# Gate logits of token tiles 4 to 7 computed earlier, and routed results handled in three pieces, in a four-layer graph and mixture-of-experts kernel

### Which function is being tuned?

```python
def _L3_ffn_ref(x, Wr, W1, b1, W2, b2):
    logits = xf @ Wr                                   # (1354, 8)
    probs = jax.nn.softmax(logits / TEMPERATURE, axis=-1)
    topk_vals, topk_idx = jax.lax.top_k(probs, TOPK)   # TOPK = 2
    topk_vals = topk_vals / jnp.sum(topk_vals, axis=-1, keepdims=True)
    ...
    for e in range(E):                                 # 8 experts, hidden width 1024
        h = jax.nn.gelu(xf @ W1[e] + b1[e])
        out = out + w[:, e:e + 1] * (h @ W2[e] + b2[e])

x = x + _L0_gnn_ref(_layernorm(x), adj, ...)
x = x + _L0_ffn_ref(_layernorm(x), ...)     # routed, "f0"
x = x + _L1_gnn_ref(_layernorm(x), adj)
x = x + _L1_ffn_ref(_layernorm(x), ...)     # routed, "f1", and two shared experts "da" and "dz"
x = x + _L2_gnn_ref(_layernorm(x), adj, ...)
x = x + _L2_ffn_ref(_layernorm(x), ...)     # Mamba scan, then two dense experts "f2"
x = x + _L3_gnn_ref(_layernorm(x), adj, adj, ...)
x = x + _L3_ffn_ref(_layernorm(x), ...)     # routed, "f3"
```

### What was edited?

The gate logits of tiles 4 to 7 are issued right after those of tiles 0 to 3, before TensorE waits for the second group's layer norm. The results of each routed layer are loaded, added and, at the end, sent out by the three chunks of tiles in place of the two groups. The layer norm keeps its two groups.

```diff
--- before.py
+++ after.py
@@ -410,7 +410,7 @@
         xb_hi = sem("xb_hi")
         xb_split = sem("xb_split")
         z_out = [sem(f"z_out{s}") for s in range(YB)]
-        z_in = [sem(f"z_in{g}") for g in range(2)]
+        z_in = [sem(f"z_in{c}") for c in range(NC)]
         z_added = sem("z_added")
         bias_in = sem("bias_in")
         h_done = sem("h_done")
@@ -529,11 +529,11 @@
                 sp.wait_ge(h_split, PAIR0[stage_] + NB * FB[stage_] // 2)
                 for n in range(YB):
                     sp.wait_ge(z_out[n], DMA * len(range(n, UNIT0[stage_] + NU, YB)))
-                for g in (0, 1):
-                    t = slice(GROUPS[g][0], GROUPS[g][-1] + 1)
+                for c in range(NC):
+                    t = slice(CHUNK_T[c][0], CHUNK_T[c][-1] + 1)
                     for r, dst in ((0, z0), (1, z1[stage_])):
                         rows_ = zd[stage_][r * TOKENS:(r + 1) * TOKENS, :].rearrange("(t p) d -> p t d", p=P)
-                        sp.dma_start(dst[:, t, 0:D], rows_[:, t, :]).then_inc(z_in[g], DMA)
+                        sp.dma_start(dst[:, t, 0:D], rows_[:, t, :]).then_inc(z_in[c], DMA)
 
             store_rows("f0", xn)
             load_blocks("f0", lambda: None)
@@ -564,12 +564,12 @@
             load_blocks("f3", lambda: sp.wait_ge(y_used, Y_BANKS + Y0["t_f3"]))
             load_rows("f3")
 
-            sp.wait_ge(z_added, 2 * ROUTE["f3"] + 1)
-            sp.dma_start(out[0:2 * TPC * P, :].rearrange("(t p) d -> p t d", p=P), x[:, 0:2 * TPC, :]).then_inc(out_done, DMA)
-            sp.wait_ge(z_added, 2 * ROUTE["f3"] + 2)
-            sp.dma_start(out[2 * TPC * P:(NT - 1) * P, :].rearrange("(t p) d -> p t d", p=P), x[:, 2 * TPC:NT - 1, :]).then_inc(out_done, DMA)
+            for c in range(NC):
+                sp.wait_ge(z_added, NC * ROUTE["f3"] + c + 1)
+                t0, t1 = CHUNK_T[c][0], min(CHUNK_T[c][-1] + 1, NT - 1)
+                sp.dma_start(out[t0 * P:t1 * P, :].rearrange("(t p) d -> p t d", p=P), x[:, t0:t1, :]).then_inc(out_done, DMA)
             sp.dma_start(out[(NT - 1) * P:N, :], x[0:LAST, NT - 1, :]).then_inc(out_done, DMA)
-            sp.wait_ge(out_done, 3 * DMA)
+            sp.wait_ge(out_done, (NC + 1) * DMA)
 
 
         @block.gpsimd
@@ -718,12 +718,13 @@
                             i += 1
                     if gates_of and g == 0:
 
-                        pe.wait_ge(h_used, H_BANKS + H0[stage] + KD)
-                        gate_logits(gates_of, range(TPC))
+                        for c in chunks:
+                            pe.wait_ge(h_used, H_BANKS + H0[stage] + KD * (c + 1))
+                            gate_logits(gates_of, CHUNK_T[c])
 
                 pe.wait_ge(h_used, H_BANKS + i)
                 if gates_of:
-                    gate_logits(gates_of, range(TPC, NT))
+                    gate_logits(gates_of, GROUPS[1])
 
             def gate_logits(stage, tiles):
                 g = ROUTE[stage]
@@ -1636,14 +1637,14 @@
                 for h in range(UW[NB - 1]):
                     output(NB - 1, h)
 
-            def combine(stage_, g):
-
-                dve.wait_ge(z_in[g], 2 * DMA * (ROUTE[stage_] + 1))
+            def combine(stage_, c):
+
+                dve.wait_ge(z_in[c], 2 * DMA * (ROUTE[stage_] + 1))
                 if stage_ == "f1":
 
                     dve.wait_ge(y_used, Y_BANKS + Y0["dz"] + TPC)
                 for r, z in ((0, z0), (1, z1[stage_])):
-                    for t in GROUPS[g]:
+                    for t in CHUNK_T[c]:
                         last = stt(x[0:rows(t), t, :], z[0:rows(t), t, 0:D], gsel[0:rows(t), r, t:t + 1], x[0:rows(t), t, :],
                                    ALU.mult, ALU.add)
                     own(last)
@@ -1651,8 +1652,9 @@
 
             def combine_and_normalise(stage_):
                 combine(stage_, 0)
+                combine(stage_, 1)
                 ln_stats(x, 0)
-                combine(stage_, 1)
+                combine(stage_, 2)
                 ln_apply(x, xn, 0)
                 ln_stats(x, 1)
                 ln_apply(x, xn, 1)
@@ -1854,7 +1856,12 @@
             blocks("f1")
             for i in range(PIECES["dz"]):
                 weights_lo("dz", 0, i)
-            dense("dz", 1.0, {1: lambda: combine("f1", 0), 2: lambda: combine("f1", 1)}, normalise_x)
+
+            def first_results():
+                combine("f1", 0)
+                combine("f1", 1)
+
+            dense("dz", 1.0, {1: first_results, 2: lambda: combine("f1", 2)}, normalise_x)
 
             dve.wait_ge(gk_in, DMA)
             own(tt(g2k[:, 0], g2k[:, 0], g2k[:, 1], ALU.add))
@@ -2097,8 +2104,8 @@
                 weights_lo("f3", 0, i)
             block_input_lo("f3", 0)
             blocks("f3")
-            combine("f3", 0)
-            combine("f3", 1)
+            for c in range(NC):
+                combine("f3", c)
 
 
 DSP_W = P + 2 * NU + 1 + SLOTS + 2 * NB + PER_E + 8 * NT + 4
```

### What did one profiled run look like?

One profiled execution on the slowest core, in us unless ns is written; L12 is line 12 of the kernel. 1 busy time (PEld: TensorE's weight loads), 2 busy tenths in 40 slices (PEclk: granted clock), 3 DMA queues, 4 the chain that ended last, 5 costly groups with the idle time before them and its releaser, 6 DMA issues.

```text
span 1711.1 us, 21920 instructions
## 1 busy us (share of the span) xinstructions
PE 1352.6 (79%) x7950; PEld 977.6 (57%) x7950; DVE 1246.8 (73%) x1886; ACT 781.9 (46%) x1410; POOL 606.4 (35%) x388
## 2 busy tenths in 40 slices
PE   3792875698899999798928979798797999379993
PEld 3682654574788876585403333333566777368873
DVE  7655667856489975667499999999555556658885
ACT  2012664025468864322575656564342112258771
POOL 1002553000277750000027979888000000056762
PEclk8795897798999999898958989899899999589997
DMA  6013675011478870110000000000400000348883
GB/s 231 1 43 117 205 228 191 34 59 32 139 242 297 276 240 21 56 41 1 0 0 0 1 1 0 1 1 0 181 23 19 1 0 0 116 164 284 297 276 120
DMA packets 70728, 168.51 MB, mean 98 GB/s; under 512 B 16226, under 2 KB 37852, under 8 KB 70108
## 3 DMA queue, kind: packets, MB, share of 16 engines
q1 hardware_dynamic: 60716, 132.24, 23.1%
q0 software_dynamic: 9904, 34.87, 5.9%
HBM read 149.96 MB, written 17.12 MB: 98 GB/s over the span
## 4 chain that ended last, share of the span: by engine, by line
DVE 36%; PE 36%; DMA 10%; issue 8%; ACT 7%; SPq 2%; POOL 1%; DVEq 0%; ACTq 0%; POOLq 0%
PE psY L872 12%; DVE work L1956 10%; PE psY L836 4%; PE psH L821 4%; DVE wparts L1470 3%; PE psY L794 3%; DMA stage<-in_w 3%; PE psY L884 3%; PE psH L778 3%; DMA adjT<-in_w 2%; ACT xn L1163 2%; DVE work L1951 2%; DVE work L1604 2%; DVE work L1938 2%; DVE x L1647 2%
## 5 line engine op out<-in xcount | busy, mean ns | idle before, releaser
L794 PE MATMUL psY<-wparts,work 128*128 128x256 f16 x1740 | 205.9, 279 | 33.7 <-DVE wparts L1470 27.3
L778 PE MATMUL psH<-V,wparts 128*128 128x256 f16 (+1 forms) x2160 | 211.9, 258 | 23.5 <-DVE wparts L1470 14.9
L1956 DVE TENSOR_TENSOR_SCAN work<-psM,carry,work 128x452 f32<-128x452 f32 x192 | 207.0, 1137 | 10.1 <-ACT psM L1342 9.9
L685 POOL TENSOR_TENSOR work<-work,wparts 128x904 f32<-128x904 f32 x96 | 201.8, 2102 | 35.4 <-DVE work L1956 31.4
L778 PEld LDWEIGHTS psH<-V,wparts 128*128 128x128 f16 x2160 | 181.6, 100 | 48.5 <-DVE wparts L1470 17.1
L794 PEld LDWEIGHTS psY<-wparts,work 128*128 128x128 f16 x1740 | 171.7, 100 | 61.7 <-DVE wparts L1470 37.6
L1015 PE MATMUL psH<-work,ident 128*128 128x452 f32 x384 | 176.6, 587 | 35.7 <-POOL work L685 22.2
L1342 ACT ACTIVATE psM<-adjT,mA 128x452 f32<-128x452 f32 x192 | 123.1, 641 | 109.2 <-DVE work L1956 109.1
L601 POOL DMA_INDIRECT V<-xd_f,gi x32 | 40.7, 1271 | 343.8 <-DVEq L1589 333.3
L1015 PEld LDWEIGHTS psH<-work,ident 128*128 128x128 f32 x384 | 68.5, 197 | 141.4 <-issue 71.5
L1163 ACT ACTIVATE xn<-psH,b 128x256 f32<-128x256 f32 (+1 forms) x360 | 134.5, 463 | 2.8 <-PE psH L778 2.7
(11 more groups left out here) (300 smaller groups left out, 2372.1 us busy)
## 6 DMA issues: line engine op xcount, KB each, us to landing
stage<-in_w SPq DMA_DIRECT2D x72, 512.0 KB, 7.3
adjT<-in_w SPq DMA_DIRECT2D x54, 512.0 KB, 7.6
xT<-in_w SPq DMA_DIRECT2D x24, 512.0 KB, 7.3
work<-in_w SPq DMA_DIRECT2D x24, 512.0 KB, 7.3
wparts<-in_w SPq DMA_DIRECT2D x18, 512.0 KB, 7.3
adjT<-in_adj SPq DMA_DIRECT2D x11, 677.0 KB, 16.4
adjT<-in_adj POOLq DMA_DIRECT2D x1, 7447.0 KB, 21.5
tmp<-in_b SPq DMA_DIRECT2D x30, 128.0 KB, 4.7
```

The costliest lines, as they stand in the source:

```text
L685: nc.gpsimd.tensor_tensor(hC[k % 2][:, b, :], hS[k % 2][:, b, :], Cs[k % 4].rearrange("p (o n) -> p o n", o=1).broadcast_to([P, 2, MW]), A ...
L778: last = nc.tensor.matmul(psH[i % H_BANKS][:, f % 2 * w:(f % 2 + 1) * w], wp[fb][:, ws, 0, wq, (kk * fb + f) * P:(kk * fb + f + 1) * P], x ...
L794: last = nc.tensor.matmul(psY[y % Y_BANKS][:, 0:D], hB[fb][s][hq][:, f, h * P:(h + 1) * P], wp[fb][:, ws, 1, wq, f * D:(f + 1) * D], start ...
L1956: nc.vector.tensor_tensor_scan(hS[k % 2][:, d, :], psA[s % 2][:, 0:MW], dBx[k % 2][:, d, :], carry[:, n * DB + d:n * DB + d + 1], ALU.mult ...
```

### How fast was the old version?

| measured | value |
| --- | --- |
| median of 3 runs | 1707.71 us (1702.6 to 1707.84) |
| the profiled execution, its own time | 1712.9 us |
| its span | 1711.1 us |
| TensorE matmul busy | 1352.6 us (79%) |
| VectorE busy | 1246.8 us (73%) |
| ScalarE busy | 781.9 us (46%) |
| GpSimd busy | 606.4 us (35%) |
| mean granted TensorE clock | 0.893 |
| chain that ended last, by engine | VectorE 36%, TensorE 36%, DMA 10% |

### What happened to the run time?

New time over old: 0.9958, so close to no change.

The kernel after takes 1699.49 us (median of 7 runs, 1697.35 to 1700.69), the kernel before 1706.56 us (7 runs, 1702.6 to 1707.84). The ratio is 0.9958, with a 95% interval of 0.9946 to 0.9969: 7.1 us less, where 9.3 us were forecast.

A forecast was written before the change was run, and what follows sets the result against it. It took the kernel, where changed, as one serial chain from logits through ranking, loads and gathers to added results; 2.3 + 1.55 + 0.2 + 2.6 + 2.8 - 0.1 = 9.3 us off 1707.7 gives 1698.4 us, range 1693.5 to 1704.

The forecast's parts named there:

- The logits ahead of the first routed layer: Before the first routed layer, moving four tiles' logits shortens the last piece by 3.5 us, delays transposes 1.2 us: gain 2.3 us.
- The logits ahead of the last routed layer: Before the last routed layer, with no idle time in the middle, moved logits gain 3.5 - 1.95 = 1.55 us.
- the prediction's slower case: Moved logits at clock 0.50, first piece landing no earlier, shifted stages at lower clock: 1713 us; slower given chance 0.04.
- The logits ahead of the second routed layer: Before the second routed layer, VectorE is held up by loaded weights, then by ranking; gain only 0.2 us.
- The results of the first routed layer: After the first routed layer, the smaller first piece lands 2.7 us earlier, less 0.1 us for a wait: 2.6 us kept.
- The end: At the kernel's end, the first piece lands some 2.9 us earlier, so the last store is issued 2.8 us earlier.
- the landing of the first piece: Two 512 KB transfers should land 6.1 us after issue, when the first 1024 KB transfer alone had landed.
- The results of the second routed layer: In the second routed layer the results landed long before, so the change loses 0.1 us.

### Why was the prediction right or wrong?

The main cause of the measured 7.1 us is that VectorE no longer waits for two transfers of 1024 KB before it adds the first routed results, but for two of 512 KB. At the end of the kernel its first add came 5.3 us after the first load was issued, in place of 9.1 us, and the stretch from that issue to the end shrank from 23.8 to 20.0 us; after the first routed layer the same stretch shrank from 24.6 to 21.8 us. With loads and stores in three pieces, but VectorE waiting for the first two, both gains were gone (23.4 and 24.65 us) and the ratio rose from 0.9958 to 0.9982. The earlier logits ahead of the first routed layer add 2.2 us.

Point by point, for what the prediction put into its sum of 9.3 us (six terms, the last a loss of 0.1 us):

- **The logits ahead of the first routed layer, 2.3 us: right.** The time from the first transpose to the copy of the logits fell from 12.24 us (in both kernels with the old order) to between 9.70 and 10.66 us in six kernels with the new order, 2.2 us on average. Some 1.6 us of it are the cheaper clock, not filled idle time: the moved tiles' logits cost 3.74 - 1.95 = 1.8 us in the middle, at a granted clock of 1.00, and took 6.14 - 2.73 = 3.4 us off the end, at 0.50. The rest, some 0.6 us, fits the time in which TensorE had waited for the second group's layer norm.
- **The logits ahead of the last routed layer, 1.55 us: the step that failed.** It priced the logits of the four moved tiles at 1.95 us in their new place, on the ground that the granted clock was 1.00 there in the one profile at hand. In the changed kernel it was 0.50 there, and all eight tiles took 7.0 us, the moved four half of that. The clock was 0.50 in five later profiles of seven, in both orders of the work. At 0.50 the old order took 15.72 and 15.73 us and the new one 15.71 to 15.72 us: the same instructions at the same price, in another order, and no idle time to fill, as the second group's layer norm was ready 0.3 us after the logits began (1455.88 against 1455.60). Where the high clock did reach the middle, the old order took 13.49 us and the new one 12.89 and 12.91 us: 0.6 us gained, not 1.55, as the clock fell before the moved logits ended (0.89 over all eight tiles, 4.2 us for them) and the second group's transposes then took 1.52 us in place of 0.85. The low clock came as the prediction's slower case had it, though only in this stretch, and it brought no loss against an old order at the same clock. The two profiles set side by side show a loss of 2.2 us here (13.49 to 15.72). The kernel with the three pieces and the old order has it too (15.72), so it is the clock's and not the moved logits'. Whether the change brings that clock about through its three pieces stays open. The high clock came in all three kernels in which VectorE adds in two groups throughout, one of them the whole change but for these adds (12.91), and the low clock in all five that add the first and last layer's results in three pieces. In the first three TensorE idled 4.89 us ahead of the first transposes, in four of the five 4.52 us. If the pieces do it, the change loses some 1.9 us here (15.72 - 13.49, less 4.89 - 4.52). Each kernel was profiled once, and the totals can't tell.
- **The logits ahead of the second routed layer, 0.2 us: open.** The time from transpose to the first reading of the logits was 14.67 and 14.91 us in the old order and 14.48 to 14.78 us in the new one. What it brings is within 0.3 us.
- **The results of the first routed layer, 2.6 us: right in size** (2.8 us), by two errors that cancel. The adds began 5.5 us after the issue in place of 8.6, 3.1 us earlier, where 2.7 were forecast (and 8.6 less the landing of 6.1 us that it used is 2.5), and the two further passes cost 0.36 us where 0.1 was allowed.
- **The end, 2.8 us: right in kind, too small by 1.0 us.** The term that was mis-sized is the landing of the first piece: it was set at 6.1 us, as the first of the two 1024 KB transfers, and measured 5.3 us, as its two halves of 512 KB are under way together from the start. That gives 3.8 us (9.1 less 5.3); the passes take 0.36 us more (9.63 against 9.27 us), and what follows the last add 0.37 us less (5.05 against 5.42). By the Trainium skill's page "DMA: Bandwidth & Descriptors", section "Anatomy of one DMA — SWDGE (gpsimd) path", a transfer on GpSimd's path costs about 2.0 us and its bytes at 436 GB/s; for the first piece's 1.05 MB that is an estimated 4.4 us. The loads here are SyncE's, and there are two in a piece. The trace agrees with the form, a fixed part that halving does not halve (5.3 us is more than half of 9.1), and has 5.3 us.
- **The results of the second routed layer, a loss of 0.1 us: too small.** It cost 1.2 us on average (0.4 to 1.7). There the results had long landed, and VectorE's adds stand ahead of its split of float32 values into float16 parts, which TensorE's last matmuls need. Four passes over four tiles in place of two over eight took 7.13 us in place of 6.70, up to VectorE's next instruction, with a wait of 0.21 us among them; TensorE idled 4.55 us in place of 4.12. That is 0.4 us of the loss. The rest came with the clock: TensorE's last matmuls took 15.6 to 16.2 us in three of four such kernels, at a granted clock of 0.71 in their first 8.4 us in the changed kernel, where it was 0.80 before. In the fourth, at 0.80, they took 14.9 us as before, and the loss was 0.4 us. With the two groups put back in this layer alone the stretch took 30.17 us, as before.

If the clock ahead of the last layer is not the change's doing, the terms as measured are 2.2 + 0 to 0.6 + 2.8 + 3.8 - 1.2 = 7.6 to 8.2 us; if it is, 2.2 - 1.9 + 2.8 + 3.8 - 1.2 = 5.7 us. Both lie inside the interval of the measured ratio (5.3 to 9.2 us), whose middle is 7.1, so the total does not decide. The forecast of 1698.4 us came within 1.1 us of the measured 1699.49 us, and part of that is luck. The end gained 1.0 us more than forecast, which makes up for the 1.1 us by which the loss in the second layer's results was too small, but not for the last layer's logits, of which at least 0.9 us too much was expected. And of the 2.2 us by which the gain fell short, the kernel before hid 1.1: over seven runs it took 1706.56 us, and not the 1707.7 us that the forecast started from. The profiled pair alone would have misled: 12.6 us between them, of which 4.2 us lie between the last layer's logits and its loads (215.3 against 211.1 us), a stretch that the change leaves alone and that took 209.3 to 212.0 us in the six other kernels. What makes such stretches vary was not settled.

On the clock: the Trainium skill's page "TensorE: Matmul & The Clock Gate", section "Part 1: The HAM clock gate (the “warmup” mystery)", says that the array's clock is halved by default and after idling and full after TensorE was busy. The trace agrees after idle time: the transposes that follow 4.5 to 4.9 us of idling ran at 0.59 in the changed kernel and 0.53 with the logits moved alone, and with matmuls in that gap they ran at 1.00. It disagrees for the logits: TensorE is shown busy for 6.8 us of 6.8 at 0.50 in the changed kernel.

### What carries over to other kernels?

Where an engine waits for a group of transfers and then works through it for longer than the next piece needs to land, split the first wait and not only the transfers; where the data landed long before, leave the passes long, as each further dependent pass costs on the critical path. Moving matmuls ahead of a wait pays by the idle time that they fill and by the difference of the clock between the two places; with neither it pays nothing, as ahead of the last layer. Compare when the awaited operand is ready with when the moved work would start. And don't carry a stretch's clock over from one profile of the kernel before: here it was 0.88 to 1.00 in three kernels and 0.50 in five, and the level did not go with the order of the work in that stretch.

### What did the runs show of the hardware?

- The profile has TensorE busy without a gap during the logits, and yet the granted clock never rose while they ran: 32 instructions took 7.0 us at 0.50 where the same 32 took 3.74 us at 1.00, and the last logits took 2.73 us for three tiles or 6.14 us for seven, at 0.50, ahead of the first and last routed layer in all eight kernels. Ahead of the first routed layer they began at 1.00 and the clock fell after them.
- The clock of a stretch differed between kernels whose code in that stretch was the same. The logits after the last layer's first transposes met 0.50 in five of eight kernels, whatever their own order, and 0.88 to 1.00 in the three in which VectorE adds in two groups throughout. One profile of each kernel does not tell whether that edit or the execution decides.
- With five added matmuls in the idle time ahead of the last gate the clock stayed at 1.00 through the transposes, and the kernel took no longer; after 1.97 us of idling behind ScalarE the logits ran at 0.50 again.
- The stretches of this 1700 us kernel that the change leaves alone, or nearly so, add up to between 1596.0 and 1607.2 us in eight executions of eight kernels, a spread of more than the whole effect of the change.
